# Down weights held in SBUF, identity products in TensorE's waits, and a list in two halves, in a four-layer mixture-of-experts tower

### What is the reference?

```python
logits = x @ router.T + router_bias
w, idx = top_k(logits, 4); w = softmax(w)
for each expert e:
    gate, up = split(x @ gate_up[e] + gate_up_bias[e])
    gate = minimum(gate, 7.0); up = clip(up, -7.0, 7.0)
    y_e = ((up + 1) * gate * sigmoid(1.702 * gate)) @ down[e] + down_bias[e]
out = x + sum over the 4 chosen e of w_e * y_e
```

### What does the change do?

In the tiled layers the down weights of all experts are loaded once into `down_w` as the stage begins; a tile's fetch holds only gate and up weights (and in layer 0 the biases), and TensorE reads the tile's expert into a register and picks its part of `down_w`. A ring slot comes free with the up product (in layer 0, with the operations that read the biases). To make room, `back` and `fronts` of layer 0 lie in `w_sb`. `stay_awake` makes products of the identity with itself that nobody reads, at three places in each of these layers. The last layer's list product is signalled for each half of the chunk, into two banks of PSUM, and the first gather waits for its own half alone.

```diff
+        def stay_awake(pe, count):
+            for _ in range(count):
+                pe.matmul(ps[:, 1, 0:P], ident, ident, start=True, stop=True)
...
-            down_at = 2 * KT * H
-            width = down_at + MT * D
-            bias_at = width
-            width += L0_BIASES if clipped else 0
+            bias_at = 2 * KT * H
+            width = bias_at + (L0_BIASES if clipped else 0)
...
+                down_w = sb(f"{tag}_down_w", [P, E, MT * D], where=st)
...
-                back = sb(f"{tag}_back", [P, top, TILES, D], where=st)
+                if many:
+                    back = w_sb[:, 0:top * TILES * D].rearrange("p (i t d) -> p i t d", i=top, t=TILES)
+                else:
+                    back = sb(f"{tag}_back", [P, top, TILES, D], where=st)
...
                         sp.dma_start(x_dram.rearrange("(t p) d -> p t d", p=P), xn[:, :, :]).then_inc(s_xd, 16)
+                        sp.dma_start(down_w[:, :, :], a[w_in][:, :, width:width + MT * D].rearrange("e p n -> p e n"))\
+                            .then_inc(s_dw, 16)
...
-                                sp.wait_ge(s_down, n - RING + 1)
+                                if clipped:
+                                    sp.wait_ge(s_least, MT * (n - RING + 1))
+                                    sp.wait_ge(s_upb, MT * (n - RING + 1))
+                                else:
+                                    sp.wait_ge(s_up, n - RING + 1)
...
-                                         a[w_in][bass.ds(e, 1), :, :].rearrange("e p n -> p (e n)"))\
+                                         a[w_in][bass.ds(e, 1), :, 0:width].rearrange("e p n -> p (e n)"))\
...
                         mm.then_inc(s_cnt, 1)
+                        stay_awake(pe, 10)
                         pe.wait_ge(s_marks, 2)
...
+                        stay_awake(pe, 10)
                         turn(0)
+                        pe.wait_ge(s_expert, 1)
+                        pe.wait_ge(s_dw, 16)
+                        whose = [None, None]
                         for n in range(NT + 1):
                             if n < NT:
+                                whose[n % 2] = pe.value_load(tile_e[n:n + 1, 0:1])
                                 pe.wait_ge(s_ring[n % RING], 16 * (n // RING + 1))
...
-                                    c = down_at + m * D
+                                    own = down_w[0:widths[m], bass.ds(whose[e % 2], 1), m * D:(m + 1) * D]
                                     mm = pe.matmul(ps[:, 4 + e % 2, 0:D], hid[0:widths[m], e % 2, m * P:(m + 1) * P],
-                                                   ring[0:widths[m], e % RING, c:c + D],
+                                                   own.rearrange("p e n -> p (e n)"),
                                                    start=(m == 0), stop=(m == MT - 1))
                                 mm.then_inc(s_down, 1)
+                        stay_awake(pe, 28)
                         pe.wait_ge(s_ytm, NT)
...
# the last layer
+                        stay_awake(pe, 8)
                         pe.wait_ge(s_marks, 2)
                         pe.wait_ge(s_hits, top)
                         for q in range(2):
                             for j, (i, t) in enumerate(pairs):
-                                mm = pe.matmul(ps[0:HCH, 7, q * 2 * E:(q + 1) * 2 * E],
+                                mm = pe.matmul(ps[0:HCH, 7 - q, 0:2 * E],
...
-                        mm.then_inc(s_sums, 1)
+                            mm.then_inc(s_sums, 1)
+                        stay_awake(pe, 10)
...
+                        stay_awake(pe, 28)
                         pe.wait_ge(s_diag, len(pairs))
...
-                        dve.wait_ge(s_sums, 1)
+                        for q in range(2):
+                            dve.wait_ge(s_sums, q + 1)
+                            dve.tensor_copy(rows_u[:, 0, q, :], ps[0:HCH, 7 - q, 0:E]).then_inc(s_rows, 1)
...
-                        pool.wait_ge(s_rows, 1)
                         def bring(n):
                             for q in range(2):
+                                if n == 0:
+                                    pool.wait_ge(s_rows, q + 1)
                                 pool.indirect_dma_start(
...
-                        pool.wait_ge(s_to, 1)
+                        pool.wait_ge(s_to, 2)
```

More of the change, by code:

```diff
@@ L2036, in tiled_experts @@
                 if many:
-                    fronts = [sb(f"{tag}_front{i}", [P, TILES, 2 * E], where=st) for i in range(3)]
+                    wide = TILES * 2 * E
+                    fronts = [w_sb[:, i * wide:(i + 1) * wide].rearrange("p (t e) -> p t e", t=TILES) for i in range(3)]
                     best = sb(f"{tag}_best", [P, TILES, 8], where=st)
@@ L2049, in tiled_experts @@
                     sem(f"{tag}_{n}", st) for n in ("least", "upb", "clip", "gates", "gt", "gfm", "db", "dbadd"))
+                s_dw = sem(f"{tag}_dw", st)
                 s_ring = [sem(f"{tag}_ring{u}", st) for u in range(RING)]
@@ L2731, in _ @@
                         dve.sem_inc(s_idx, 1)
-                        dve.wait_ge(s_sums, 1)
[L2733 to L2744, removed]
+                        for q in range(2):
+                            dve.wait_ge(s_sums, q + 1)
+                            dve.tensor_copy(rows_u[:, 0, q, :], ps[0:HCH, 7 - q, 0:E]).then_inc(s_rows, 1)
+                            signal(dve.tensor_copy(tokens_at[:, q, :], ps[0:HCH, 7 - q, 0:E]))
+                            slots = ps[0:HCH, 7 - q, E:2 * E]
+                            link(dve.scalar_tensor_tensor(out=spare_at[:, q, :], in0=slots, scalar=0.0, in1=spare[:, :],
+                                                          op0=ALU.is_equal, op1=ALU.mult))
+                            link(dve.scalar_tensor_tensor(out=tokens_at[:, q, :], in0=slots, scalar=float(PADDED),
+                                                          in1=tokens_at[:, q, :], op0=ALU.mult, op1=ALU.add))
+                            dve.scalar_tensor_tensor(out=rows_u[:, 1, q, :], in0=tokens_at[:, q, :],
+                                                     scalar=float(SPARE - PADDED), in1=spare_at[:, q, :],
+                                                     op0=ALU.add, op1=ALU.add).then_inc(s_to, 1)
@@ L3030, in layout @@
         "l0_experts": np.concatenate([
-            experts(gu[:, :, :D], gu[:, :, D:], i["L0_ffn_down_proj"]),
-            i["L0_ffn_gate_up_bias"].reshape(L0_E, L0_BIASES, P).transpose(0, 2, 1)], 2),
+            experts(gu[:, :, :D], gu[:, :, D:]),
+            i["L0_ffn_gate_up_bias"].reshape(L0_E, L0_BIASES, P).transpose(0, 2, 1),
+            experts(i["L0_ffn_down_proj"])], 2),
         "l1_experts": experts(i["L1_ffn_W2"], i["L1_ffn_W1"], np.pad(i["L1_ffn_W3"], pad_in)),
```

### Where does the old version spend its time?

How to read it: one execution, slowest core, us unless ns; L and a number is a source line. 1 busy time by engine, 2 the same in 40 slices (tenths; PEclk the granted TensorE clock), 3 DMA queues, 4 the chain that set the end, 5 groups by cost and what they waited for, 6 DMA issues and landing times. The chain is left out here.

```text
span 896.3 us, 14432 instructions
## 1 busy us (share of the span) xinstructions
PE 683.8 (76%) x5185; PEld 589.6 (66%) x5185; DVE 413.9 (46%) x1106; ACT 241.3 (27%) x606; POOL 350.4 (39%) x410
## 2 busy tenths in 40 slices
PE   4497763499998667479976775886999877739995
PEld 4475653388787546478874563665999854439994
DVE  5835857644433145611113475386543536541211
ACT  2122310135544013022220240042454224201120
POOL 1227531346553112144323315431676459324311
PEclk9888875589999878679996796888899977859998
DMA  9102100479998641279943300210222412064703
GB/s 369 46 0 47 13 1 29 137 233 322 315 304 273 197 142 28 70 258 294 294 164 110 48 3 0 47 13 1 71 71 82 176 37 21 7 226 155 289 21 96
DMA packets 69556, 112.23 MB, mean 125 GB/s; under 512 B 43669, under 2 KB 55349, under 8 KB 65397
## 3 DMA queue, kind: packets, MB, share of 16 engines
q1 hardware_dynamic: 59909, 90.13, 31.5%
q0 software_dynamic: 6432, 16.00, 5.9%
q10 hardware_dynamic: 3152, 5.26, 1.6%
HBM read 97.52 MB, written 13.84 MB: 124 GB/s over the span
## 5 line engine op out<-in xcount | busy, mean ns | idle before, releaser
L2200 PEld LDWEIGHTS ps<-l0e_xg_fm,l0e_ring 128*128 128x128 f32 x544 | 66.9, 200 | 19.8 <-DMA l0e_ring<-in_l_experts 11.6
L2200 PE MATMUL ps<-l0e_xg_fm,l0e_ring 128*128 128x128 f32 x544 | 72.3, 288 | 8.2 <-DMA l0e_ring<-in_l_experts 4.6
L301 POOL TENSOR_TENSOR norm_r<-norm_ve,const_sb 128x2 f32<-128x2 f32 (+1 forms) x30 | 21.0, 701 | 105.3 <-DVE norm_ve L294 82.1
L2200 PE MATMUL ps<-l1e_xg_fm,l1e_ring 128*128 128x128 f32 (+1 forms) x408 | 51.2, 284 | 4.5 <-DMA l1e_ring<-in_l_experts 3.4
L2200 PEld LDWEIGHTS ps<-l1e_xg_fm,l1e_ring 128*128 128x128 f32 (+1 forms) x408 | 49.3, 190 | 7.7 <-DMA l1e_ring<-in_l_experts 5.5
L861 PE MATMUL ps<-x_fm,w_sb 128*128 128x296 f32 x208 | 54.2, 413 | 0.0
L2106 POOL DMA_INDIRECT l0e_xg_tm<-x_scratch,l0e_rows_u x34 | 33.2, 975 | 40.2 <-PE ps L2181 33.6
L861 PEld LDWEIGHTS ps<-x_fm,w_sb 128*128 128x128 f32 x208 | 39.4, 190 | 11.6
L2121 POOL DMA_INDIRECT l0e_y_scratch<-l0e_y_tm,l0e_rows_u x34 | 33.6, 988 | 26.1 <-ACT l0e_y_tm L2283 23.2
L359 PE MATMUL ps<-const_sb,xn 128*128 128x128 f32 x70 | 16.4, 369 | 35.8 <-DVE xn L328 35.5
L2467 DVE TENSOR_TENSOR l1e_hid<-ps,l1e_gate_sb 128x256 f32<-128x256 f32 (+1 forms) x34 | 10.5, 351 | 68.2 <-PE ps L2200 68.2
(11 more groups left out here) (461 smaller groups left out, 1775.4 us busy)
## 6 DMA issues: line engine op xcount, KB each, us to landing
l0e_ring<-in_l_experts SPq DMA_DIRECT2D x34, 770.0 KB
l1e_ring<-in_l_experts SPq DMA_DIRECT2D x17, 1088.0 KB
expert_w<-in_l_experts SPq DMA_DIRECT2D x4, 2048.0 KB
l_more_w<-in_l_experts SPq DMA_DIRECT2D x4, 2048.0 KB
expert_w<-in_l_experts SPq DMA_DIRECT2D x8, 768.0 KB
w_sb<-in_weights SPq DMA_DIRECT2D x2, 1032.0 KB, 13.2
w_sb<-in_weights SPq DMA_DIRECT2D x1, 1968.0 KB, 17.0
pat<-in_patches SPq DMA_DIRECT2D x5, 384.0 KB, 6.4
```

The source lines that it names most:

```text
L301: pool.tensor_tensor(r[:, t0:t1], ve[:, t0:t1], power, ALU.pow).then_inc(s_rstd, 1)
L2200: mm = pe.matmul(ps[0:widths[m], which, m * P:(m + 1) * P], ring[:, n % RING, c:c + widths[m]], xg_fm[:, n % 2, k, :], start=(k == 0), sto ...
```

### What were the times without the change?

| | |
|---|---|
| median of 3 runs | 903.6 us (895.66 to 904.5) |
| profiled execution, its own time | 898.18 us |
| span of its trace | 896.3 us |
| mean granted TensorE clock | 0.855 |
| TensorE busy | 683.8 us (76%) |
| VectorE / ScalarE / GpSimd busy | 413.9 / 241.3 / 350.4 us |
| moved by DMA | 112.23 MB, mean 125 GB/s |
| weight fetches of layer 0 | 34 of 770 KB |
| weight fetches of layer 1 | 17 of 1,088 KB |

### What happened to the run time?

Faster: a run takes 2.9% less time than it did.

The changed kernel takes 874.14 us (median of 4 runs, 873.13 to 880.2), the kernel before 901.26 us on the same chip: a ratio of 0.9706, 95% interval 0.9637 to 0.9776, faster by 27 us. The profiled execution was the slowest of the four, 880.2 us with a span of 878.6 us, so the two traces are 17.7 us apart and not 27.

The account below looks back on a forecast made before the run. It took layer 0's tile stream as bound by nearly level TensorE and DMA queues, and the lists by TensorE's waits and low clock. Gains of 25 us less 6 and 1 us left about 18 us: 885 us, range 870 to 900.

Parts of the forecast that it names:

- The size of layer 0's stream: Layer 0's tile stream: 26 tiles at 3.1 us instead of 3.39 us each, a gain of 7.5 us.
- What bound that stream: Layer 0's tile stream: DMA queues, 97% busy, hold TensorE up; with two thirds of the bytes TensorE alone sets the pace.
- Layer 1's stream: Layer 1's tile stream: of 3.4 us of TensorE idle, 3 us is taken back.
- The register read on TensorE: Both tiled layers: reading the expert's number and forming addresses costs 0.12 us a tile, 6 us over 51 tiles.
- The price named for the slower side: Register read stalls TensorE 0.8 us per tile, 41 us, giving about 919 us; slower by over 1% had chance 0.10.
- The clock at layer 0's first tiles: Layer 0's first two tiles: identity products hold or raise TensorE's clock, saving 1.75 us on each.
- Half of layer 0's list product: Layer 0's list: a held or raised clock saves about half of the 4.48 us list product, 2 us.
- Layer 0's last sum, 1.4 us: Layer 0's last sum, which began at a clock of 0.71: identity products ahead of it save 1.4 us.
- Layer 1, estimated by scale: Layer 1's clock gain from identity products, scaled from layer 0's 7 us to its shorter work: 4 us.
- The last layer, estimated by scale: The last layer's clock gain from identity products, scaled from layer 0's 7 us to its shorter work: 3 us.
- The split list, 1 us sooner: Last layer's list: signalling it by halves lets the first gather leave about 1 us sooner.
- Identity products that overrun a wait, 1 us against: Where the clock is low, ten identity products last 4.7 us and can overrun a wait, removing about 1 us.

### Why was the prediction right, and which steps missed?

The main cause of the measured gain is twofold, about half each. First, TensorE hardly waits for weight fetches any more in the two tile streams, as the next fetch into a freed ring slot now lands before its tile's turn: 7.04 us in layer 0 and 4.77 us in layer 1. Second, its clock is up in more of the places where work begins after a wait, above all at layer 0's first tile (its 16 products 2.02 us instead of 3.75) and the last layer's first expert (32 products 4.26 us instead of 5.63). With the held weights alone the kernel took 889.7 us and with the identity products alone 888.0 us, against 898.7 us before; with both and the split list it took 874.1 us, against 901.3 us before. The two alone add up to 19.7 of the 27 us. Of the rest, 2.7 us is what the kernel with the identity products alone lost again in layer 0's stream; the remainder, the split list's share in it, is divided by no run.

**The size of layer 0's stream: right.** The prediction took 26 tiles from 3.39 to 3.1 us each, 7.5 us in all. Measured was 3.12 us for a tile, 7.04 us.

**What bound that stream: wrong.** The step that failed is that the capacity of the DMA queues, 97% busy in the row that was read, held TensorE up, so that only fewer bytes could free it. Fewer bytes did free it, but not for that reason. Four kernels, all with the held weights, the identity products and the split list, show what counted (the steady parts of the two streams, layer 0's tiles 7 to 33 and layer 1's tiles 2 to 16, counted from 0, us):

| | slot free after the down product | slot free after the up product |
|---|---|---|
| full fetch, 770 / 1,088 KB | 89.39; 63.41 | 81.10; 58.47 |
| small fetch, 514 / 704 KB | 82.56; 58.47 | 81.06; 58.47 |

With the full fetch and the early release the queues were 93% busy, just as with the full fetch and the late release, and in 77 us TensorE's weight loads waited 0.8 us for fetches and its products not at all, against 16.9 and 8.2 us with the late release. A slot of four that comes free with its down product leaves two tile periods, 6.2 us, until its next fetch is needed, and the 0.34 us in which SyncE issues it comes off that. There a full fetch took 6.2 us at the median and up to 9.1 us from issue to landing. A small fetch with the same late release took 4.7 us at the median and 6.1 us at most. A release by the up product gives one tile more, an estimated 9 to 10 us (three periods of 3.11), and then the 6.9 us of a full fetch, 8.7 us at most, hardly shows. Once the down weights are held, either half is nearly enough for the streams: the early release alone takes 8.3 us off layer 0's, the small fetch alone 6.8 us, both together 8.3 us. The Trainium skill, "Perfetto Trace Analysis", section "Identifying the Most-Contended Engine", says that occupancy misleads for DMA, because there are 16 engines, and asks for HBM utilization instead. The traces agree that it misleads: at a share of 0.93 the stream took 81.10 us with 320 GB/s or 89.39 us with 302 GB/s.

**Layer 1's stream: under-sized.** The prediction took back 3 of the 3.4 us of idle in one row, and 4.77 us came. The idle time of the products, 3.44 us, is less than what the stream loses. The other 1.33 us is busy time, 59.80 us before and 58.47 after for the same products, as each restart after a wait is slower (24 products in 2.92 us instead of 2.82; in layer 0, 16 in 2.05 instead of 2.02).

**The register read on TensorE: over-sized.** The prediction charged 6 us for 51 tiles. A tile period without a wait was 3.11 us before (203.05 to 206.16) and is 3.12 us now (196.35 to 199.47); in layer 1 it is 4.18 us in both. The second tile of layer 0 waits 0.94 us instead of 0.61 at its start, but it does so too, 0.95 us, with the identity products alone and no register read. So the read and the address arithmetic do not show in the period while products are queued. The price named for the slower side, 0.8 us for a tile, is absent.

**The clock at layer 0's first tiles: right in size, shown in part.** 1.75 us on each of two tiles was forecast, 3.89 us came from tile 0 to 7. With the identity products taken out of the changed kernel the first tile fell back to 3.76 us; in all six kernels with them it took 2.02 us. But the second tile took 2.02 us even without them, and tiles 0 to 7 then took 26.25 us. So 1.6 us of the 3.89 hangs on the products by this comparison; the rest lies in when the clock rose in the trace before, which the runs do not settle.

**Half of layer 0's list product: missed.** It took 4.48 us in the traces of all eight kernels (the one before, the changed one and six variants). The products ahead of it kept TensorE fully busy from 153.2 to 157.8 us at a clock of 0.50, and it stayed at 0.50 until 166.4. Stretches of the changed kernel: the identity products, the wait, the list product, the next identity products (length, busy of five engines, clock, DMA share, GB/s):

```profile
153.20:157.80 4.60, 4.60 (x21) 4.33 (x21) 4.19 (x16) 0.00 (x0) 0.00 (x0) 0.50 1.05 397
157.80:162.10 4.30, 0.02 (x1) 0.00 (x0) 4.23 (x5) 0.00 (x0) 3.19 (x2) 0.50 0.82 278
162.10:166.40 4.30, 4.29 (x21) 4.30 (x21) 2.49 (x5) 1.55 (x2) 0.00 (x0) 0.50 0.05 18
166.40:170.70 4.30, 3.79 (x21) 3.60 (x21) 2.71 (x12) 0.00 (x0) 2.40 (x3) 0.68 0.11 30
```

In layer 1 the same ten products did raise it: the list product took 1.41 or 1.42 us instead of 2.32 in all six traces that have them, with 0.4 to 0.5 us of wait between.

**Layer 0's last sum, 1.4 us: about right on the average, absent in this pair.** The sum took 10.56 us in the changed kernel's trace against 10.28 before. Over the eight traces it was 1.6 us shorter with identity products ahead of it (8.87 to 10.56 us in five, 10.28 to 11.88 in three without).

**Layer 1, estimated by scale: over-sized.** Layer 1 gained 2.1 us at its start and lost 1.0 from its last tile to the end of its sum, where 4 were forecast, and even the 2.1 is in part luck. Its list and first two tiles together took 32.1 and 32.2 us in the two kernels without identity products, and 29.8, 30.0, 31.6, 32.2, 32.4 and 32.6 us in the six with them. The first tile's 24 products took 5.46 us without; with them it was 4.46 us in two kernels, 5.1 and 5.2 in two and still 5.46 in two. The two fast ones are those where the wait between the identity products and the tile's rows was shortest, 1.8 and 1.9 us; in the others it was 2.3 to 3.6 us.

**The last layer, estimated by scale: under-sized.** It gained 6.6 us where 3 for the clock and 1 for the split were: 2.21 in its list, 3.19 in its first two experts and 1.23 in its last sum. The first expert's 32 products took 4.26 us instead of 5.63, a pause of 1.28 us in its down product went with it, and the last sum took 4.56 us instead of 5.94. Two timelines of TensorE, the last layer before and after the change:

```profile
796.66 2.81 PE L2594 MATMUL ps<-l_marks,l_hits 128*80 128x16 f32 x20 [4.70 <-DVE l_hits L2725]
804.37 0.80 PE L2625 MATMUL ps<-const_sb,l_xp_tm 80*128 80x80 f32 x4 [4.90 <-DMA l_xp_tm<-x_scratch,l_rows_u]
805.89 5.63 PE L2613 MATMUL ps<-l_xp_fm,expert_w 128*128 128x148 f32 x32 [0.72 <-DVE l_xp_fm L2755]
...
887.80 5.94 PE L2658 MATMUL ps<-l_back,l_diag 128*128 128x256 f32 x20 [7.94 <-DMA l_back<-l_y_scratch]
```

```profile
785.60 1.64 PE L2619 MATMUL ps<-l_marks,l_hits 128*80 128x16 f32 x20 [1.49 <-DVE l_hits L2752]
787.09 4.04 PE L396 MATMUL ps<-const_sb 128*128 128x128 f32 x20
791.38 0.50 PE L2651 MATMUL ps<-const_sb,l_xp_tm 80*128 80x80 f32 x4 [0.25 <-DMA l_xp_tm<-x_scratch,l_rows_u]
792.61 4.26 PE L2639 MATMUL ps<-l_xp_fm,expert_w 128*128 128x148 f32 x32 [0.72 <-DVE l_xp_fm L2781]
...
871.33 4.56 PE L2685 MATMUL ps<-l_back,l_diag 128*128 128x256 f32 x20 [1.69 <-DMA l_back<-l_y_scratch]
```

**The split list, 1 us sooner: right for the gather, less for the expert.** Two kernels whose last-layer list product ran at the lower clock differ there in the split. First the one with the identity products alone and the list in one piece, then the changed kernel without the identity products ahead of the tiled layers' last sums (start us, us, what, count [idle before]):

```profile
792.45 2.80 PE L2605 MATMUL ps<-l_marks,l_hits 128*80 128x16 f32 x20 [1.08 <-DVE l_hits L2738]
...
796.32 1.03 POOL L2813 DMA_INDIRECT l_xp_tm<-x_scratch,l_rows_u  x1 [4.87 <-DVE l_rows_u L2747]
```

```profile
779.77 2.81 PE L2618 MATMUL ps<-l_marks,l_hits 128*80 128x16 f32 x20 [1.08 <-DVE l_hits L2751]
...
782.31 1.03 POOL L2826 DMA_INDIRECT l_xp_tm<-x_scratch,l_rows_u  x1 [3.54 <-DVE l_rows_u L2760]
...
782.43 4.61 PE L396 MATMUL ps<-const_sb 128*128 128x128 f32 x20
...
786.84 0.74 PE L2650 MATMUL ps<-const_sb,l_xp_tm 80*128 80x80 f32 x4
```

From the start of the list product to the first gather it is 3.87 us without the split and 2.54 with it, 1.33 us sooner. From the router product to the first expert only 0.5 us of it is left (22.76 and 22.22 us).

**Identity products that overrun a wait, 1 us against: absent in the changed kernel's trace, found elsewhere.** In the changed kernel TensorE still waited 0.25 to 1.88 us after the ten products ahead of each layer's first rows. In the second timeline above it did not wait at all: the products took 4.61 us at the lower clock, and the rows were turned 4.53 us after their gather had left, 4.48 in one other kernel, against 3.8 to 4.0 us in the other six. By these figures the overrun took back about 0.6 us of what the split had gained there.

**The total.** 885 us was forecast, 18 us of gain; 23 us stand in the touched stretches of the two traces and 27 us in the medians. By these stretches the two streams gave 11.8 us where 10.5 were forecast, and all that was hoped for from the clock and the split gave 11.3 where 15 were (layer 0 3.5 for 7, layer 1 1.1 for 4, the last layer 6.6 for 4). The 7 us set against them, 6 for the register read and 1 for the overrun, were not paid. So part of the nearness is luck, gains that were counted too high against a cost that was not there. The other 4 us, between the stretches and the medians, are not assigned to any place.

### What carries over to other kernels?

A stream that waits for its ring while the DMA share stands at 0.9 or more need not be short of bandwidth: compare the time from issue to landing with the tile periods that remain after a slot is freed, and free the slot earlier or shrink the fetch, whichever is cheaper. Here, once the down weights had left the ring, moving one wait gave layer 0's stream all that both together gave, 8.3 us. Identity products in a wait paid most where heavy work followed at once, as at layer 0's first tile and the last layer's first expert. Each place should be read for itself and in more than one run: the clock was never up for layer 0's list product, and at layer 1's first tile it rose early in only two of six kernels.

### What did the runs show of the hardware?

- The DMA engines were 93% busy both in a stream that waited for its fetches (302 GB/s) and in one that did not (320 GB/s).
- Ahead of layer 0's list product, 20 passes of identity products took 4.55 to 4.61 us in five traces, without a rise of TensorE's clock, and 3.85 us in one (full fetches, early release), so that there it had risen; a gap of 4.3 to 5.0 us follows, and the list product took 4.48 us in every trace. In the changed kernel, after this gap of 4.3 us and another 4.3 us of list products it rose. The Trainium skill, "TensorE: Matmul & The Clock Gate", section "What's actually happening", says that the low level is the default, that activity releases it, and that the moment varies with where the first product lands. The traces agree on the scatter: the last layer's list product took 1.62 to 1.64 us in three kernels with identity products ahead of it and 2.80 to 2.81 us in three others with the same ones. Ahead of layer 0's list product, though, 4.6 us of unbroken activity did not release it in five traces of six.
- An untouched stretch came in two lengths. From the end of layer 0's sum to layer 1's router product six traces took 50.8 to 51.6 us and two took 55.7 and 55.8: the changed kernel, and the one with the held weights alone, which has no identity products. The clock makes it, as the 20 output products of layer 1's attention show (4.55 us at a clock of 1.00 before the change, 7.49 us at 0.60 after it). What sets which of the two a run gets stays open; it is as large as the effects that were looked for in single places. The untouched 300 us between the end of layer 1's sum and the last layer's router product also came in two lengths, 300.5 to 303.2 us in five traces and 306.0 to 307.2 in three. The changed kernel's trace has the longer one of both, and its execution was the slowest of its four, by 5 to 7 us. The output products, before and after:

```profile
355.15:359.70 4.55, 4.55 (x20) 3.69 (x20) 2.44 (x9) 0.00 (x0) 0.44 (x1) 1.00 0.00 0
```

```profile
344.11:351.60 7.49, 7.49 (x20) 5.79 (x20) 2.72 (x10) 0.00 (x0) 0.71 (x1) 0.60 0.01 2
```

- A register read from SBUF and a register-based operand address for each tile cost TensorE nothing that the period shows (3.11 and 3.12 us) while products were queued.
